# The feed-forward's first product as three bf16 passes over split tokens

**Trace summary.** How to read it: one execution, slowest core, us unless ns; L and a number is a source line. 1 busy time by engine, 2 the same in 40 slices (tenths; PEclk the granted TensorE clock), 3 DMA queues, 4 the chain that set the end, 5 groups by cost and what they waited for, 6 DMA issues and landing times. The chain is left out here.

```text
span 1610.7 us, 32690 instructions
## 1 busy us (share of the span) xinstructions
PE 1422.9 (88%) x10442; PEld 882.4 (55%) x10442; DVE 1233.5 (77%) x3600; ACT 922.3 (57%) x1837; POOL 826.3 (51%) x1261
## 2 busy tenths in 40 slices
PE   0379899999999999999993997999997998999996
PEld 0355344444434433444431447888886447888885
DVE  7984777777777788778763685888886786888886
ACT  8863666666666676666663564444442664444442
POOL 0020433333334343433331688888873689887873
PEclk9999999999999999999996998999998998999998
DMA  3020122111111111111103100000001000000001
GB/s 125 0 77 8 47 55 54 53 51 48 46 36 50 53 51 36 52 53 47 48 8 85 64 27 8 1 1 2 1 13 35 8 1 1 1 2 1 1 9 45
DMA packets 70319, 52.53 MB, mean 33 GB/s; under 512 B 10049, under 2 KB 68673, under 8 KB 69826
## 3 DMA queue, kind: packets, MB, share of 16 engines
q1 hardware_dynamic: 70210, 51.18, 11.5%
HBM read 17.06 MB, written 8.39 MB: 16 GB/s over the span
## 5 line engine op out<-in xcount | busy, mean ns | idle before, releaser
L714 ACT ACTIVATE p_sb<-tile_ps 128x1024 f32<-128x1024 f32 x320 | 326.9, 1022 | 143.5 <-PE tile_ps L1221 143.4
L545 POOL TENSOR_SCALAR_AFFINE_SELECT p_sb<-p_sb 128x256 f32<-128x256 f32 (+1 forms) x448 | 192.4, 445 | 411.0 <-ACT p_sb L714 410.6
L986 DVE CUSTOM_DVE_ANT_0 fill_ps<-fill_ps,mask_bf 128x512 f32<-128x512 f32 (+1 forms) x512 | 309.1, 648 | 56.4 <-PE fill_ps L1186 54.6
L1921 PE MATMUL z_ps<-fold,dft 128*128 128x128 f32 x1536 | 189.0, 281 | 15.9 <-POOL fold L1516 15.9
L1238 PE MATMUL o_ps<-p_sb,v_aug 128*32 128x512 f32 (+3 forms) x2048 | 192.3, 449 | 1.1 <-POOL p_sb L545 1.1
L1921 PEld LDWEIGHTS z_ps<-fold,dft 128*128 128x128 f32 x1536 | 183.1, 198 | 17.9 <-POOL fold L1516 14.2
L980 DVE TENSOR_REDUCE mx<-fill_ps 128x4 f32<-128x1024 f32 (+1 forms) x128 | 122.2, 955 | 35.1 <-PE fill_ps L1191 34.0
L1221 PE MATMUL tile_ps<-qs,ks 64*128 64x512 bf16 (+3 forms) x1024 | 125.5, 303 | 20.0 <-ACT p_sb L714 18.5
L1523 POOL TENSOR_TENSOR yb<-yT,bias_y 128x512 f32<-128x512 f32 x64 | 84.8, 1325 | 111.6 <-DVE yT L1808 111.6
L1186 PE MATMUL fill_ps<-ks,qs 62*128 62x512 bf16 (+3 forms) x1024 | 133.7, 299 | 3.9 <-DMA ks<-parts 3.3
L1935 PE MATMUL w_ps<-wout,yg 128*128 128x256 f32 x512 | 134.2, 407 | 0.1
(11 more groups left out here) (202 smaller groups left out, 2854.8 us busy)
## 6 DMA issues: line engine op xcount, KB each, us to landing
qs<-parts SPq DMA_DIRECT2D x96, 128.0 KB, 2.5
ks<-parts SPq DMA_DIRECT2D x96, 128.0 KB, 2.5
x_sb<-in_x SPq DMA_DIRECT2D x16, 256.0 KB, 2.8
x_scratch<-x SPq DMA_DIRECT2D x16, 256.0 KB, 2.3
qs<-mrow SPq DMA_DIRECT2D x128, 4.0 KB
xin<-x_scratch SPq DMA_DIRECT2D x16, 128.0 KB, 2.2
xin<-x_scratch SPq DMA_DIRECT2D x32, 64.0 KB, 2.1
out<-res SPq DMA_DIRECT2D x16, 128.0 KB, 1.9
```

What stands on the lines that cost most here:

```text
L545: last = nc.gpsimd.affine_select(out=blk, in_=blk, compare_op=ALU.is_ge, fill=0.0, base=0, pattern=[[0, 4 if i == 4 else 2], [way, P]], ch ...
L714: nc.scalar.activation(p_sb[:, k % 2, i], tile_ps[:, :, :], ACT.Exp).then_inc(exped, 1)
L986: last = nc.vector.tensor_tensor_reduce(src, src, mask_bf[:, qb % 2, S - width:S], 1.0, LOWEST, ALU.add, ALU.max, mx[:, g % 2, 2 * b + pr, ...
L1921: last = mm(z_ps[cur][:, col * P:(col + 1) * P], dft[:, block_, :], src, start=i == 0, stop=i == len(terms) - 1)
```

**Timings so far.**

| | before |
|---|---|
| median of 3 runs | 1611.54 us (1610.11 to 1611.98) |
| profiled execution | 1612.57 us, its span 1610.7 us |
| PE (matmul) busy | 1422.9 us, 88% |
| DVE (VectorE) busy | 1233.5 us, 77% |
| ACT (ScalarE) busy | 922.3 us, 57% |
| POOL (GpSimd) busy | 826.3 us, 51% |

**Reference program.**

```python
def _quantize(W):
    gamma = jnp.mean(jnp.abs(W))
    return jnp.clip(jnp.round(W / (gamma + EPS)), -1.0, 1.0)
h = jax.nn.relu(jnp.einsum('bsd,fd->bsf', xn, _quantize(W1)) + b1)   # xn: B x 512 x 128, W1: 512 x 128
out = jnp.einsum('bsf,df->bsd', h, _quantize(W2)) + b2
...
xn = _layernorm(x, axis=-1)
x = x + attention(xn, W_qkv, W_o) + ffn(xn, W1, b1, W2, b2)          # layer 0, 16 heads, causal
xn = _layernorm(x, axis=-1)
x = x + s4d(xn, ...) + experts(xn, ...)                              # layer 1
```

**Patch.** The quantised W1 is written in bf16 into a buffer of its own, `w1s`. The normalised tokens are split into three bf16 parts (high, middle, low) that add up to the float32 value; GpSimd does this for the next batch in four operations, spread over groups 1 to 3 of the preceding slot, into one of two copies of `x3`. The split of batch 0 stands in GpSimd's start. The product becomes three bf16 matmuls into the same PSUM bank.

```diff
+        w1s = sb("w1s", [P, FF], BF16)
+        x3 = sb("x3", [P, 2, 3, S], BF16)
+        x3_rest = sb("x3_rest", [P, S])
...
             if g == 1:
                 if nxt:
+                    m[0].append(("split", 0))
...
             if g == 2:
                 if nxt:
-                    m[0].append(("stack", 0))
+                    m[0] += [("stack", 0), ("split", 1)]
+                    m[2].append(("split", 2))
...
+                if nxt:
+                    m[0].append(("split", 3))
...
                     self.clear_v(1)
+                    for i in range(4):
+                        self.split(0, 0, i)
                     pool.wait_ge(loaded, 16 * N_LOADS)
...
+                def split(self, n, par, i):
+                    src, at_n = xnT[:, par], at(n, 1, 1)
+                    if i == 0:
+                        pool.wait_ge(xT_taken, at_n)
+                        if not (isinstance(n, int) and n < 2):
+                            pool.wait_ge(ffn1_put, at(n, NF, -NF))
+                        pool.nop(nofuse=True)
+                        nc.gpsimd.tensor_copy(x3[:, par, 0, :], src).then_inc(x3_high, 1)
+                    if i == 1:
+                        pool.wait_ge(x3_high, at_n)
+                        nc.gpsimd.tensor_tensor(x3_rest[:, :], src, x3[:, par, 0, :], ALU.subtract).then_inc(x3_left, 1)
+                    if i == 2:
+                        pool.wait_ge(x3_left, at_n)
+                        pool.nop(nofuse=True)
+                        nc.gpsimd.tensor_copy(x3[:, par, 1, :], x3_rest[:, :]).then_inc(x3_mid, 1)
+                    if i == 3:
+                        pool.wait_ge(x3_mid, at_n)
+                        nc.gpsimd.tensor_tensor(x3[:, par, 2, :], x3_rest[:, :], x3[:, par, 1, :], ALU.subtract).then_inc(x3_ready, 1)
...
+                            if kind == "split":
+                                self.split(n + 1, 1 - par, i)
...
-                        last = nc.vector.tensor_scalar(w, w, MAGIC, -MAGIC, ALU.add, ALU.add)
+                        last = nc.vector.tensor_scalar(w1s[:, :] if k == 0 else w, w, MAGIC, -MAGIC, ALU.add, ALU.add)
...
                     if kind == "ffn1":
-                        mm(misc_ps[:, :], w1[:, i * P:(i + 1) * P], xnT[:, xpar], start=True, stop=True).then_inc(ffn1_put, 1)
+                        pe.wait_ge(x3_ready, at(m, 1, 1))
+                        for part in range(3):
+                            last = mm(misc_ps[:, :], w1s[:, i * P:(i + 1) * P], x3[:, xpar, part, :], start=part == 0, stop=part == 2)
+                        last.then_inc(ffn1_put, 1)
```

More of the change, by code:

```diff
@@ L250, in conv_and_attention @@
         x_biased = sem("x_biased")
+        x3_high, x3_left, x3_mid, x3_ready = sem("x3_high"), sem("x3_left"), sem("x3_mid"), sem("x3_ready")
         ffn2_put, ffn2_taken = sem("ffn2_put"), sem("ffn2_taken")
```

**Effect.** Run time went down by 1.1%.

| | before | after |
|---|---|---|
| median | 1610.75 us (1610.11 to 1611.98, 5 runs) | 1593.86 us (1591.99 to 1595.14, 5 runs) |
| span of the profiled execution | 1610.7 us | 1593.4 us |
| ratio after / before | | 0.9887, 95% interval 0.9872 to 0.9902 |

The change makes the kernel faster by 16.9 us, 1.1%. The forecast was 1597 us, in a range of 1590 to 1607.

What follows compares the result with a forecast made beforehand. TensorE was taken to limit the attention part, busy 66.84 of 70 us. From 1610.75 us, 64 products gain 15 us, splits in the loop cost 0 and the start 1: predicted 1597 us, range 1590 to 1607.

Steps and rivals of the forecast that it cites:

- The price of a product: TensorE's queue, attention part: three bf16 passes and a weight load take 0.75 us instead of 1.06, gaining 0.31 per product.
- The deduction for ScalarE: Steps with a product: ScalarE's 1.71 us of work leaves 0 to 0.3 us room; 0.23 counted per product, 15 us.
- No cost of the splits in the loop: GpSimd's four added operations per batch, 5 us of some 42, fit its idle time and count 0.
- The start: Before GpSimd's loop: four added split operations cost up to 5 us, counted as 1.

**Why the prediction was right.**

**Main cause.** TensorE's queue limits the attention part, and the first product of the feed-forward holds it for 0.75 us instead of 1.06. The time of a batch is read from one addition of the feed-forward's result to the residual on VectorE to the next. In the ten even batches in the middle it fell from 43.68 to 42.48 us, 0.30 us for each of the four products. With the product changed and GpSimd's splits of the tokens left out of the slots a batch took 42.47 us; with the splits and the old float32 product it took 43.68 us, and the kernel 1611.74 us beside 1611.28. So the gain of 16.9 us is that of the product.

**The price of a product: right.** The prediction estimated 0.75 us for three bf16 passes from a row of two 256-column matmuls in 0.39 us. Measured were 0.75 us (from 506.35 to 507.10 us in the trace), and with one pass less 0.53 us: 0.22 us per pass of 512 columns, where 0.21 was estimated. The float32 product cost 1.06 us, as much as nearly five bf16 passes. The Trainium skill, "FP8 and Floating Point Precision", section "TensorE Precision Notes", says that a true FP32 product makes four passes; the trace agrees in so far as 4 x 0.22 is 0.88 of the 1.06 us. The rest, 0.18 us, is about the length of one weight load in float32 (188 ns; 97 ns in bf16), but no run shows that it is one. The trace itself has two matmul records per product, not four, and the prediction spoke of two passes.

**The deduction for ScalarE: the term that was mis-sized.** The prediction took 0.08 us off each product, since the tile of scores waits for the exponential and ScalarE has 1.71 us of work in a step. In fact 0.30 of 0.31 us arrived on average: 64 x 0.30 = 19.3 us where 15 were counted. The prediction's own rows had the room for this step: the exponential ended at 513.79 us and the tile of scores started at 514.19, 0.40 us later, which is more than the 0.31 taken away. The prediction wrote "between 0 and 0.3" instead and deducted a part. This step fell from 2.11 to 1.81 us, still above 1.76, where the wait for ScalarE begins.

The deduction was not empty, though. The second of a batch's four products had only 0.20 us of room before the change (its exponential ends at 505.28, the tile starts at 505.48). Its step fell from 1.91 to 1.76 us and stopped there, for ScalarE: 0.15 us instead of 0.30. TensorE got the other 0.15 back within the same batch, since a later wait for ScalarE's eviction fell from 0.40 to 0.24 us; the prediction had no term for this. With two passes instead of three the bound shows more: TensorE stood 0.31 us behind the second product for the exponential, the step of 1.76 us stayed, and the pass of 0.22 us was worth only 0.15 on average.

**No cost of the splits in the loop: right.** They take 3.5 us of GpSimd per batch (5 were counted) and cost each of the ten even batches at most 0.01 us. In 320 to 740 us GpSimd's wait for the exponentials before its masks fell from 238.0 to 194.3 us; the split filled waiting time. VectorE was not slowed either: its masked maxima took 648 ns before and after.

**The start: near in size, for another reason.** One microsecond was counted for four operations ahead of GpSimd's loop. The first eviction of the feed-forward came 1.1 us later though its product is 0.3 us shorter, so the start cost 1.4. But the way was another one: twelve copies of VectorE took 7.88 instead of 5.36 us beside the split. That the size came out near is luck. With the split moved behind them they took 5.34 us, and the eviction came 0.7 us earlier.

**What eats the rest.** 19.3 less 1.4 for the start is 17.9 us. The second and third interval between residual additions gave 2.2 us less than 1.20 each (43.87 to 43.43, 45.15 to 45.38). Against that, the part of the kernel after the last addition, where nothing was changed, took 785.9 us instead of 787.7, and no run explains this. That leaves 17.4 us, and the profiled span fell by 17.3. That the forecast lies near the result is in part luck: it deducted some 4 us for ScalarE that were not lost there, and 2 us were lost elsewhere, where it had counted 1. In the second interval a fill waits 1.07 us for a transfer of K's parts, and none waited there in the kernel before:

```profile
223.85 0.39 PE L1224 MATMUL fill_ps<-ks,qs 62*128 62x512 bf16 x2 [1.07 <-DMA ks<-parts]
```

The wait in the second interval seems to belong to the change: it is there in all four other changed kernels too, 0.81 to 1.06 us, also in the one that has the splits and the old product (44.46 us for the interval instead of 43.87) and in the one with no splits in the slots. What in them makes it is not known. So that the splits cost nothing is shown for the ten even batches and not for the first ones.

In the third, TensorE stood 1.28 us for the same transfer, and then its clock was lower for some microseconds: the granted clock is 0.90 in 260 to 270 us and 0.93 in 270 to 280, while it was 1.00 in both before the change. This is the product of probabilities and values, which takes 1.06 us elsewhere, at the lower of the two levels (1.2 instead of 2.4 GHz) for most of its length:

```profile
267.59 0.39 PE L1224 MATMUL fill_ps<-ks,qs 62*128 62x512 bf16 x2 [1.28 <-DMA ks<-parts]
267.91 1.83 PE L1276 MATMUL o_ps<-p_sb,v_aug 128*32 128x512 f32 x8
```

The third interval was 45.38 us. In the kernel before, the wait there was 1.38 us and the clock did not fall. As the third interval also came out between 43.03 and 43.72 us in the four other kernels, it is not put down to the change. Why these transfers land late in the first batches only, was not tried.

**What to carry to other kernels.**

A float32 matmul whose weights are exact in bf16 can be replaced by three bf16 passes over a split of the moving operand, and here that took 0.75 instead of 1.06 us of TensorE's queue; it pays where TensorE's queue is the limiter and another engine has idle time for the split. To count what arrives, look at every place where the product stands, not at one: at each, measure the room from the end of what the next piece of TensorE waits for to the start of that piece. Here it was 0.40 us or more at three of four products, where all of the 0.30 arrived, and 0.20 at one, where the step stopped at 1.76 us against 1.71 us of work on ScalarE. What is cut off there may come back at a later wait, as it did here. Read the gain from the distance between repeated marks in the loop, which agreed within 0.01 us, while whole runs varied by 3 us.

**What the runs showed of the hardware that was not expected.**

Twelve VectorE copies of 32x64 float32 within SBUF took 5.36 us before the change and 7.88 us while GpSimd also ran its two copies and two subtractions of 128x512 within SBUF; the middle one of the twelve went from 218 to 390 ns:

```profile
L878 DVE COPY k_lh<-k_out x12: 211/218/1821, 116.5 to 121.7; 32x64 f32<-32x64 f32 x12
```

```profile
L913 DVE COPY k_lh<-k_out x12: 210/390/1821, 116.5 to 124.2; 32x64 f32<-32x64 f32 x12
```

In the loop the same GpSimd operations did not slow VectorE's masked maxima, whose scores come from PSUM. The Trainium skill, "SBUF — State Buffer", section "Who interferes with whom", says that a VectorE instruction in a mode with two ports, which copies can enter, and GpSimd exclude each other from a shared pair of ports; that a VectorE instruction with two SBUF inputs contends with GpSimd instructions that read SBUF; and that one with at most one SBUF input outside these modes does not contend. Both observations agree with it: the copies grew by 2.5 us, the maxima by nothing. That these copies ran in such a mode is not to be seen in the trace.

The 5.36 us were not undisturbed either. The slowest copy of the twelve, 1821 ns, is there in the kernel before too, where GpSimd clears a buffer from 116.88 to 118.73 us. A second one, starting at 119.1 us, took 1171 ns there beside GpSimd's addition of the bias:

```profile
118.91 1.27 POOL L532 TENSOR_TENSOR xb<-x_sb,b2f 128x512 f32<-128x512 f32 x1
```

The others took about 0.22 us each. So nearly half of the 5.36 us seems to be the same contention; no run took the clearing or the addition away.
